# Zero products on TensorE, fewer weight loads, and low parts of w1 by granule in a kernel for a compressed interaction network

## What was changed

The two layouts of w0 lie side by side in memory and come in three loads instead of four; the loads of chunk 0's tiles are cut at other places and interleaved with them. VectorE clears 128 columns of v, and TensorE multiplies these zeros 10, 2 and 4 times ahead of the waits for tiles 0, 1 and 2 of chunk 0, into a PSUM tile used later. ScalarE makes the first half of w1's high parts between the two halves of h1 of chunk 0, and the second half after the high part of granule 1; chunk 0's direct part is left later. GpSimd makes w1's low parts in four quarters, two ahead of granule 1's low part and two ahead of granule 3's. One tile of chunk 0's granule 1 is now split. The result is gathered in a free part of xn.

```diff
-OPENING_SPLIT = ((0, 0, 2, 2, 2), (3, 2, 2, 2, 3))
+OPENING_SPLIT = ((0, 1, 2, 2, 2), (3, 2, 2, 2, 3))
+IDLE_PRODUCTS = (10, 2, 4, 0)
...
-        w0a = sb("w0a", [P, T0, P])
-        w0b_res = sb("w0b_res", [P, T0 * P])
-        w0b = w0b_res[:, :].rearrange("p (t o) -> p t o", o=P)
-        res = w0b_res[:, 0:4 * (P + 1)].rearrange("p (r c) -> p r c", c=P + 1)
+        w0s = sb("w0s", [P, T0, 2, P])
+        w0a = w0s[:, :, 0, :]
...
             def load_w0(part, some):
-                sp.dma_start(w0a[:, some, :], w0_straight[:, some, :]).then_inc(w0_loaded[part], 16)
-                sp.dma_start(w0b[:, some, :], w0_mirrored[:, some, :]).then_inc(w0_loaded[part], 16)
+                sp.dma_start(w0s[:, some, :, :].rearrange("p t k o -> p (t k o)"),
+                             w0[:, 2 * P * some.start:2 * P * some.stop]).then_inc(w0_loaded[part], 16)
             load_near_part(0, 0, NEAR + 1, opening_loaded[0])
             load_w0(0, slice(0, 1))
-            load_w0(1, slice(1, T0))
-            load_near_part(0, NEAR + 1, NEAR + 3, opening_loaded[1])
-            load_near_part(0, NEAR + 3, NEAR_TILES, xn_loaded[0])
+            load_near_part(0, NEAR + 1, NEAR + 2, opening_loaded[1])
+            load_w0(1, slice(1, 3))
+            load_near_part(0, NEAR + 2, NEAR_TILES, xn_loaded[0])
+            load_w0(2, slice(3, T0))
...
                 for t in range(GROUP):
-                    if i == 0 and t < 2:
-                        pe.wait_ge(w0_summed, t + 1)
+                    if i == 0:
+                        for _ in range(IDLE_PRODUCTS[t]):
+                            pe.matmul(prod_d[:, 0, 0:P], v[:, 0:P], v[:, 0:P], start=True, stop=True)
+                        pe.wait_ge(w0_summed, (t + 1) // 2 + 1)
...
+            pe.wait_ge(zeros_ready, 1)
             opening(0, acc0)
...
-                    if i == 0 and j in (2, 3):
-
-                        pe.wait_ge(w_lo_ready, j + 1)
+                    if i == 0:
+                        pe.wait_ge(w1_lo_ready, j)
                     layer1(i, j, acc0 if i == last else acc1)
...
                     if i == 0 and t == 0:
-                        sum_w0(1, slice(1, T0))
+                        sum_w0(1, slice(1, 3))
+                    if i == 0 and t == 2:
+                        sum_w0(2, slice(3, T0))
...
+            dve.memset(v[:, 0:P], 0.0).then_inc(zeros_ready, 1)
             sum_w0(0, slice(0, 1))
             opening(0)
...
                 for j in range(i == last, GRANULES):
-                    if i == 0 and j in (2, 3):
-                        some = slice((j - 2) * T1 // 2, (j - 1) * T1 // 2)
-                        pool.wait_ge(w_hi_ready, j)
-                        pool.tensor_tensor(w1_lo[:, some, :], w1s[:, some, :], w1_hi[:, some, :].bitcast(F32),
-                                           ALU.subtract).then_inc(w_lo_ready, 1)
+                    if i == 0 and j in (1, 3):
+                        pool.wait_ge(w_hi_ready, 2 + j // 2)
+                        for quarter in range(j - 1, j + 1):
+                            some = slice(quarter * GROUP, (quarter + 1) * GROUP)
+                            pool.tensor_tensor(w1_lo[:, some, :], w1s[:, some, :], w1_hi[:, some, :].bitcast(F32),
+                                               ALU.subtract).then_inc(w1_lo_ready, 1)
...
-            act.wait_ge(w0_summed, 2)
+            act.wait_ge(w0_summed, 3)
             act.activation(w0_hi[:, :, :], w0a[:, :, :], ACT.Copy).then_inc(w_hi_ready, 1)
             act.wait_ge(b0_loaded, 16)
             for i in range(chunks):
                 leave_hidden0(i, 0)
                 if 0 < i < last:
                     make_hi(i, 0)
+                if i == 0:
+                    w1_hi_half(0)
                 leave_hidden0(i, 1)
                 if 0 < i < last:
                     make_stack_hi(i)
-                leave_direct0(i)
-                if i == 0:
-                    w1_hi_half(0)
-                    w1_hi_half(1)
+                if i:
+                    leave_direct0(i)
...
                     make_hi(i, j)
+                    if i == 0 and j == 1:
+                        w1_hi_half(1)
+                    if i == 0 and j == 2:
+                        leave_direct0(i)
```

More of the change, by code:

```diff
@@ L56, in granule, with cin_kernel @@
     return 1 + GRANULES * i + j if i >= 0 else 0
-def cin_kernel(nc, x_near, x_far, x_cols, w0_straight, w0_mirrored, b0, w1, b1, w2, b2, ident, pick_b, out):
+def cin_kernel(nc, x_near, x_far, x_cols, w0, b0, w1, b1, w2, b2, ident, pick_b, out):
     chunks = x_near.shape[0] // P
@@ L105, in cin_kernel @@
         xn = sb("xn", [P, XN_RING, NEAR_TILES, CHUNK])
+        res = xn[:, chunks % XN_RING, 0:2, :].rearrange("p t c -> p (t c)")[:, 0:4 * (P + 1)].rearrange(
+            "p (r c) -> p r c", c=P + 1)
         xf = sb("xf", [P, XF_RING, GROUP, CHUNK])
@@ L131, in cin_kernel @@
         prod_d = psum("prod_d", [P, DVE_TILES, CHUNK])
-        w0_loaded = [sem(f"w0_loaded{part}") for part in range(2)]
+        zeros_ready = sem("zeros_ready")
+        w0_loaded = [sem(f"w0_loaded{part}") for part in range(3)]
         w1_loaded = [sem(f"w1_loaded{half}") for half in range(2)]
@@ L144, in cin_kernel @@
         w_hi_ready = sem("w_hi_ready")
-        w_lo_ready = sem("w_lo_ready")
+        w0_lo_ready = sem("w0_lo_ready")
+        w1_lo_ready = sem("w1_lo_ready")
         fields4_ready = sem("fields4_ready")
@@ L329, in _ @@
                     if i == 1:
-                        pe.wait_ge(w_lo_ready, 2)
+                        pe.wait_ge(w0_lo_ready, 2)
                     layer0(i, acc0)
@@ L393, in sum_w0 @@
             def sum_w0(part, some):
-                dve.wait_ge(w0_loaded[part], 32)
-                dve.tensor_tensor(w0a[:, some, :], w0a[:, some, :], w0b[:, some, :], ALU.add).then_inc(w0_summed, 1)
+                dve.wait_ge(w0_loaded[part], 16)
+                dve.tensor_tensor(w0a[:, some, :], w0a[:, some, :], w0s[:, some, 1, :], ALU.add).then_inc(w0_summed, 1)
             def opening(i):
@@ L401, in opening @@
                         dve.wait_ge(opening_loaded[2 * i], 16)
-                    elif i == 0 and t < GROUP - 1:
+                    elif i == 0 and t == 1:
                         dve.wait_ge(opening_loaded[1], 16)
@@ L442, in _ @@
             dve.tensor_tensor(w0_hi[mid, GROUP, :], w0a[mid, GROUP, :], w0_hi[mid, GROUP, :].bitcast(F32),
-                              ALU.subtract).then_inc(w_lo_ready, 1)
+                              ALU.subtract).then_inc(w0_lo_ready, 1)
             opening(1)
@@ L651 @@
     arrays = {
-        "x_near": x_near, "x_far": x_far, "x_cols": x_cols, "w0_straight": straight, "w0_mirrored": mirrored,
+        "x_near": x_near, "x_far": x_far, "x_cols": x_cols, "w0": np.ascontiguousarray(np.stack([straight, mirrored], axis=2)).reshape(P, -1),
         "b0": np.asarray(L0_rec_b0).reshape(P, 1), "w1": w1, "b1": np.asarray(L0_rec_b1).reshape(P, 1),
```

## What the kernel has to compute

```python
# x: (512, 32, 32); W0: (128, 1024); W1: (128, 2048); W2: (1, 2048)
h = x
for i, (W, b) in enumerate(zip(Ws, bs)):
    O, H = W.shape[0], h.shape[1]
    z = jnp.einsum('bhd,bmd,ohm->bod', h, x, W.reshape(O, H, F))
    z = jax.nn.relu(z + b[None, :, None])
    if i < n_layers - 1:
        h, direct = z[:, :O // 2, :], z[:, O // 2:, :]
    else:
        direct = z
    directs.append(direct)
return jnp.sum(jnp.concatenate(directs, axis=1), axis=-1)
```

## The kernel as it stood

| what | value |
|---|---|
| median of 3 runs | 524.31 us (524.22 to 526.0) |
| profiled execution, its own time | 525.03 us |
| its span | 523.1 us |
| PE busy | 508.2 us (97%) |
| POOL busy | 479.0 us (92%) |
| DVE busy | 459.2 us (88%) |
| ACT busy | 446.1 us (85%) |
| chain that ended last | PE 95%, ACT 1%, DMA 1%, issue 1%, DVE 1% |

### Its profile

One profiled execution on the slowest core, in us unless ns is written; L12 is line 12 of the kernel. 1 busy time (PEld: TensorE's weight loads), 2 busy tenths in 40 slices (PEclk: granted clock), 3 DMA queues, 4 the chain that ended last, 5 costly groups with the idle time before them and its releaser, 6 DMA issues.

```text
span 523.1 us, 5439 instructions
## 1 busy us (share of the span) xinstructions
PE 508.2 (97%) x1890; PEld 346.3 (66%) x1890; DVE 459.2 (88%) x346; ACT 446.1 (85%) x542; POOL 479.0 (92%) x164
## 2 busy tenths in 40 slices
PE   3989999999999999999999999999999999999996
PEld 1356766767667676766767676677666767676674
DVE  4899898989989899998989999999898989999762
ACT  1789989898998989889898998989899898998951
POOL 0399999999999999999999999999999999999991
PEclk9999999999999999999999999999999999999999
DMA  7945555342555424455433455534355542442000
GB/s 268 415 198 202 202 212 200 138 165 111 208 202 210 184 96 158 177 211 202 171 154 107 192 202 211 200 112 159 143 211 202 203 165 91 178 187 91 0 1 20
DMA packets 13850, 88.40 MB, mean 169 GB/s; under 512 B 2176, under 2 KB 4608, under 8 KB 5760
## 3 DMA queue, kind: packets, MB, share of 16 engines
q1 hardware_dynamic: 13824, 88.06, 43.6%
HBM read 87.79 MB, written 0.26 MB: 168 GB/s over the span
## 4 chain that ended last, share of the span: by engine, by line
PE 95%; ACT 1%; DMA 1%; issue 1%; DVE 1%; POOL 0%; SPq 0%; DVEq 0%; ACTq 0%
PE acc L252 31%; PE acc L270 18%; PE acc L257 18%; PE acc L258 18%; PE u L305 3%; PE acc L266 1%; PE acc L263 1%; PE acc L262 1%; PE acc L333 1%; DMA xn<-in_x_near 1%; PE acc L294 1%; ACT h L540 0%; POOL w_lo L499 0%; DVE prod L406 0%; ACT h L535 0%
## 5 line engine op out<-in xcount | busy, mean ns | idle before, releaser
L505 POOL TENSOR_TENSOR lo<-prod,hi 128x1536 fp32r<-128x1536 f32 (+1 forms) x157 | 473.2, 3062 | 12.7 <-ACT hi L515 12.7
L515 ACT ACTIVATE hi<-prod 128x1536 fp32r<-128x1536 f32 (+1 forms) x157 | 202.7, 1309 | 38.1 <-DVE prod L372 35.9
L257 PE MATMUL acc<-hi,w_hi 128*128 128x512 f32 x407 | 222.9, 548 | 0.0
L372 DVE TENSOR_TENSOR prod<-xf,h 128x2048 f32<-128x2048 f32 x64 | 146.3, 2286 | 24.7 <-PE acc L270 22.4
L252 PE MATMUL acc<-prod,w1s 128*128 128x512 f32 x328 | 162.6, 595 | 2.2 <-issue 1.3
L258 PE MATMUL acc<-hi,w_lo 128*128 128x512 f32 x407 | 160.3, 394 | 0.0
L372 DVE TENSOR_TENSOR prod<-xn,h 128x2048 f32<-128x2048 f32 x64 | 129.7, 2026 | 7.1 <-PE acc L270 3.9
L270 PE MATMUL acc<-lo,w_hi 128*128 128x512 f32 x407 | 120.3, 395 | 0.0
L257 PEld LDWEIGHTS acc<-hi,w_hi 128*128 128x128 f32 x407 | 76.7, 189 | 48.3 <-issue 35.5
L258 PEld LDWEIGHTS acc<-hi,w_lo 128*128 128x128 f32 x407 | 76.7, 189 | 48.1 <-issue 37.4
L270 PEld LDWEIGHTS acc<-lo,w_hi 128*128 128x128 f32 x407 | 77.0, 189 | 18.5
(11 more groups left out here) (51 smaller groups left out, 270.4 us busy)
## 6 DMA issues: line engine op xcount, KB each, us to landing
xn<-in_x_near SPq DMA_DIRECT2D x30, 1536.0 KB, 6.4
xf<-in_x_far SPq DMA_DIRECT2D x32, 1024.0 KB, 6.7
xn<-in_x_near SPq DMA_DIRECT2D x4, 512.0 KB, 5.8
xt<-in_x_cols SPq DMA_DIRECT2D x16, 128.0 KB, 6.1
xn<-in_x_near SPq DMA_DIRECT2D x1, 1024.0 KB, 9.5
w1s<-in_w SPq DMA_DIRECT2D x2, 512.0 KB, 10.7
out<-w0b_res SPq DMA_DIRECT2D x1, 258.0 KB, 2.8
w0a<-in_w_straight SPq DMA_DIRECT2D x1, 256.0 KB, 3.8
```

Of the source, the lines that this page charges most:

```text
L257: pe.matmul(acc[:, :], w_hi[t], hi[:, place, t, :], start=False, stop=False)
L372: dve.tensor_tensor(prod[:, n % RING, 0:whole, :], fields[:, 0:whole, :], by.unsqueeze(1).broadcast_to([P, whole, CHUNK]), ALU.mult).then_ ...
L505: pool.tensor_tensor(lo[:, place, some, :], prod[:, place, some, :], hi[:, place, some, :].bitcast(F32), ALU.subtract).then_inc(lo_ready, 1)
L515: act.activation(hi[:, n % RING, some, :], prod[:, n % RING, some, :], ACT.Copy).then_inc(hi_ready, 1)
```

## Timing with the edit

Change in run time: -0.22%.

| what | before | after |
|---|---|---|
| median of 16 runs | 525.06 us (524.22 to 526.0) | 523.75 us (523.33 to 524.84) |
| ratio, 95% interval | | 0.9978 (0.997 to 0.9986) |
| profiled execution, its own time | 525.03 us | 524.25 us |
| its span | 523.1 us | 522.2 us |
| PE busy | 508.2 us (97%) | 512.8 us (98%) |

The kernel became faster by 0.2%: a ratio of 0.9978 on 525.06 us is 1.2 us. In the rows xn and xf are the two parts of a chunk's fields that VectorE makes products of: xn for layer 0 and granules 1 and 3, xf for granules 2 and 4. The first view is the timeline of the kernel after, for the same work as the earlier trace rows, with the zero products ahead of it and GpSimd's granule 2 and the first product of chunk 1's layer 0 behind it.

The account below looks back on a forecast made before the run. TensorE's nearly unbroken stream was taken as the bound, so only its earlier start counts. Sooner arrivals and the weights' new order end granule 4 at 33.6 instead of 35.0 us, gaining 1.4 us: 522.9 us, range 521.8 to 524.2.

Parts of the forecast that it names:

- only TensorE's entry into its stream counts: TensorE, 60 to 510 us: busy for 449.24 of 450.00 us, so the change wins only by starting its unbroken stream sooner.
- The rival that it named: Chunk 1: extra GpSimd work makes lo tiles late, arrivals don't move, costing a microsecond: 525.4 us; no separate chance given.
- the faster opening would hardly get through, and bytes would hold the next stage: Chunk 0's opening ends near 12.8 us instead of 15.4; little passes on, as the next stage waits for xn and xf.
- earlier first tiles: Chunk 0's opening: first tiles come sooner, which with the later pace ends it near 12.8 us instead of 15.4.
- the 0.4 to 0.8 us forecast: Arrivals of xn and xf: shifted by 0.4 to 0.8 us only, with the same bytes in one issue fewer.
- the zero products help: TensorE, chunk 0's opening: first true products run at the later pace; before, six took 4.40 us, twelve later ones 5.80.
- the early half of w_hi and low parts by granule take the first off the path: GpSimd in chunk 0: its first w_lo, 2.40 us and ending on the path at 23.77 us, leaves the path.
- The end of the sum: Chunk 0: granule 3 starts near 26.4 us, its lo holds TensorE about 0.9 us, granule 4 ends at 33.6 us.
- The prediction's gain of 1.4 us: End of chunk 0's granule 4 on TensorE: 33.6 instead of 35.0 us, a gain of 1.4 us that the stream keeps.

## Afterwards

### Why the prediction was right, and which step of it was not

**The main cause.** The change gained 1.2 us of 525, and the new loads gave it: in the two traces they brought chunk 0's tile 1 1.2 us sooner, and chunk 1's tiles and xf 0.79 us sooner. With the new loads alone the kernel before took 523.65 us (ratio 0.998, interval 0.997 to 0.9991), as with the whole change (523.75 us, 0.9978); with the new order of the weights' work alone it took 524.61 us (0.9995, with 1 in the interval). Which part of the new loads does it, the wider loads of w0 or the new cuts and order of the tiles, was not tried. Without the zero products the changed kernel kept its whole gain (0.9976), and with the old order of the weights' work too, as far as the interval tells (0.9982). With the old loads put back the changed kernel took 524.82 us (0.999, interval 0.9981 to 0.9998).

**How the bytes become time.** In the trace xf lets VectorE start granule 2's product at 19.26 us instead of 20.05; ScalarE's high part, then GpSimd's low part (22.73 us instead of 23.71), GpSimd's second w_lo and granule 3's low part follow back to back, and TensorE waits for the last of them at 30.00 us. In eight kernels the start of GpSimd's low part of granule 2 and TensorE's start on chunk 1 lie 10.94 to 11.13 us apart, though the first moved from 21.57 to 24.31 us. When the load of xf was put ahead of the second half of w1, the median fell to 522.94 us. Two things held that low part before: GpSimd's first w_lo until 23.71 us, and the high part, which waited for xf, until 23.43. Moving one alone could have let it begin 0.3 us sooner at most. That the loads alone move both is argued from their times, not seen: their one trace is of their slowest execution, in which w_lo held the low part until 23.58 us.

**That only TensorE's entry into its stream counts: right.** TensorE was busy for 449.24 of 450 us in the middle before and for 448.97 after. It came to chunk 1 at 33.68 us instead of 34.82, and of these 1.14 us a longer wait for ScalarE at 84.5 us (1.03 us instead of 0.76) took 0.27 back, which the prediction had not counted. The rival that it named, low parts that come late through chunk 1, did not come: TensorE was busy for all of 25 us from 35 to 60 us, before and after.

**That the faster opening would hardly get through, and bytes would hold the next stage: right.** The opening of chunk 0 ended at 13.6 us instead of 15.4. The prediction had 12.8, from the faster pace and from "earlier first tiles". Only tile 1 came earlier (VectorE began its product at 7.25 us instead of 8.43); tile 2's product began at 9.67 us, hardly sooner than before (9.71). But VectorE waited for xn at 14.10 and for xf at 19.26 us. The arrivals moved by 0.79 us, the upper end of the 0.4 to 0.8 us forecast, and granule 1 began at 18.93 us where 19.2 was said.

**That the zero products help: right for the pace, nothing for the time.** Two products took 1.10 us at 8.08 us, and the four of tiles 2 and 3 took 2.05 us, where six had taken 4.40 us. Without the zeros six took 4.32 us, and the time stayed. The pace differs between traces: without zeros the six took 4.32 us in one kernel and 5.77 us in another with the same loads, and in one of the four kernels with zeros the first two products took 2.04 us all the same. The Trainium skill, in "TensorE: Matmul & The Clock Gate", section "Part 1: The HAM clock gate", says that an idle TensorE runs at 1.2 GHz and a busy one at 2.4, and that the slow beginning varies between runs of one kernel. The rows of 4.32 and 5.77 us fit this, but they are of two kernels, and no kernel here was traced twice.

**The step that failed: "the early half of w_hi and low parts by granule take the first off the path", counted as a second part of the gain.** The new order did take w_lo off the path (its first quarters ran from 16.50 us), but the shorter opening does nearly the same without it. With the new loads, the zeros and the old order of the weights' work, ScalarE came to w1 at 19.03 us instead of 20.23, the first w_lo ran from 20.16 us and was done before granule 2's high part, and granule 2's low part began at 22.72 us, as with the new order (22.73). What the order itself gives there is 0.16 us: TensorE's start on chunk 1 follows that low part by 10.95 us with it and by 11.11 to 11.13 without. Beyond that it looks like a safeguard, which was not tried by itself: in one execution of the loads alone, in which the whole opening ran at the slow pace, w_lo began at 21.25 us and held granule 2's low part until 23.58 us.

**The end of the sum.** Granule 3 started at 26.46 us (26.4 was said), and its low part held TensorE until 30.00 us, for 0.65 us (0.9 was said). The prediction's gain of 1.4 us stands against 1.14 us in the two traces and 1.2 us by the ratio. The median of 523.75 us lies inside the stated range of 521.8 to 524.2 and 0.85 us above the predicted 522.9, mostly because the sum was taken from 524.31 us, the median of three runs, where 16 runs gave 525.06.

### What to carry to other kernels

When a stage runs through several engines, look for the one instruction whose start moves the end in step (here GpSimd's low part of granule 2), and see what releases it: two holders had to go, the late xf and the late w_lo. In a start-up that waits for bytes, try the order and the cuts of the first loads first: here they gave the whole gain, and the zero products gave none. Dummy work queued ahead of a wait can get in the way when the data are late and the clock has fallen: eight short products took 1.80 us ahead of a tile that was ready.

### What the runs showed of the hardware that was not expected

The traffic has a hole near 9 us, and a shallower hole goes with an earlier xf. Each line is the packet count of the DMA view from 8.5 to 10.5 us, first of the kernel before:

```profile
DMA packets 217, 0.27 MB, mean 135 GB/s; under 512 B 151, under 2 KB 151, under 8 KB 217
```

then of the kernel after:

```profile
DMA packets 310, 0.76 MB, mean 382 GB/s; under 512 B 120, under 2 KB 120, under 8 KB 291
```

From 8 to 10 us the three profiles with the old loads show 174, 176 and 277 GB/s, four of the five with the new loads 328 to 395, and the fifth 243; in that one xf let VectorE start at 19.86 us instead of 19.26. So in these traces the new loads make the hole shallower, and do not rule it out. As an estimate, 328 instead of 174 GB/s over 2 us is 0.31 MB more, which takes 0.73 us at the 420 GB/s that both kernels moved from 12 to 16 us: about the 0.79 us by which xf came sooner. That xf was issued sooner (6.27 us instead of 6.85) is not the reason: with the old order of the weights' work it was issued at 6.68 us, and VectorE started on it at 19.27 us. The packets in the hole are mostly of 4 bytes, as the rows of b0 are. The Trainium skill, in "DMA: Bandwidth & Descriptors", section "Specifications", asks for 512 B or more for full rate. But the kernel before, from 18 to 20 us, moved more small packets at 408 GB/s:

```profile
DMA packets 524, 0.82 MB, mean 408 GB/s; under 512 B 448, under 2 KB 448, under 8 KB 448
```

And the change's own line above has 120 of them at 382 GB/s. Small packets alone are therefore not the cause. What makes the hole was not tried and stays open.

TensorE's clock fell after a short idle: with the old loads and the zeros it idled for 2.85 us until 10.28 us, and the granted clock, after 1.00 from 10 to 11 us, read 0.66 from 11 to 12 us and 0.50, the 1.2 GHz level, from 12 to 13. In the beginning of a run that column did not show the slow level: it read 1.00 before from 10 to 15 us, where six products took 4.40 us and their weight loads first came 0.86 us apart, against 0.43 us from 16 us on.
